# Exchanged query rows by DMA instead of by a second projection, and the rotation of one query part spread over seven places

### What does this kernel compute?

```
q = (x @ Wq).reshape(b, n, N_HEADS, HEAD_DIM)
...
xr = x.reshape(b, n, h, p, half, 2)
x1, x2 = (xr[..., 0], xr[..., 1])
out = jnp.stack([x1 * cos - x2 * sin, x1 * sin + x2 * cos], axis=-1)
...
logits = jnp.einsum('bqhd,bkhd->bhqk', q, k) * scale
```

### What does the change do?

The projection by `wq2` and the load of `wq2` are gone, so `q_half` and `q_out` run once for each half and k. The exchanged rows are written by two DMAs from `qr` (64 partitions of 2 KB each): in half 0 ACT issues them behind its copy, in half 1 SP does, ahead of its loop over the units. The semaphore `k_stored` is split in three, and each query part waits for the store of its own key part. `store_q(0, 1)` moves behind the loads of the experts' weights for q = 3. DVE's rotation of half 1, which was seven operations in place (2, 7), becomes one operation a place, from (2, 7) to (3, 5).

```diff
+            def swap_rows(half, k):
+                sp.wait_ge(S("q_out"), 2 * half + k + 1)
+                for n in range(2):
+                    sp.dma_start(tmpq_of[half][n:P:2, k, :], qr[1 - n:P:2, k, 512 * half:512 * half + 512])\
+                      .then_inc(S(f"q_swapped{k}"), 16)
...
-            store_q(0, 1)
             sp.wait_ge(S("tw_stored"), 64)
             for n in range(3):
                 load_tw(3, n)
+            store_q(0, 1)
...
             load(wout, "wout", "ld_heads")
+            for k in range(2):
+                swap_rows(1, k)
             for u in range(LAG, UNITS):
...
-                else:
-                    pe.wait_ge(S("q_out"), 1)
-                    q_half(0, 1, 0, 4)
...
-                if f < 2:
-                    q_half(0, f, 1, 2 + f)
+                if f == 0:
+                    q_half(0, 1, 2)
...
-                if 0 <= job < 6:
+                if 0 <= job < 4:
...
             if n == 0:
-                eng.wait_ge(S("k_stored"), 288)
-                eng.wait_ge(S("q_out"), 4 * half + 2 * k + 2)
+                eng.wait_ge(S("q_out"), 2 * half + k + 1)
+                eng.wait_ge(S(f"q_swapped{k}"), 32 * (half + 1))
...
             if n == 3:
+                eng.wait_ge(S("k_stored0"), 96)
                 done(eng.tensor_copy(parts[:, 0, k, hs], q), 0)
...
+                act.activation(qr[:, k, 512 * half:512 * half + 512], bank(at), ACT.Copy).then_inc(S("q_out"), 1)
+                if half == 0:
+                    act.wait_ge(S("q_out"), k + 1)
+                    for n in range(2):
+                        act.dma_start(tmpq_of[0][n:P:2, k, :], qr[1 - n:P:2, k, 0:512])\
+                           .then_inc(S(f"q_swapped{k}"), 16)
...
             def side(s, i):
-                if (s, i) == (LAG, 7):
-                    rotate(v, link, 1, 0)
+                n = 8 * (s - LAG) + i - 7
+                if 0 <= n < 7:
+                    rotate_step(v, link, 1, 0, n)
```

More of the change, by code:

```diff
@@ L367, in store_k @@
                         sp.dma_start(kd[16 * k:16 * k + 16, c, a, :, :], parts[:, c, k, :])\
-                          .then_inc(S("k_stored"), 16)
+                          .then_inc(S(f"k_stored{c}"), 16)
             store_bc(0)
@@ L400, in _ @@
                     load(wq1[:, :, :], "wq1", "ld_late")
-                    load(wq2[:, :, :], "wq2", "ld_late")
             load_c(SCANS - 1)
@@ L404, in _ @@
             load_tw(2, 2)
+            def swap_rows(half, k):
[3 more added lines that the diff above has]
+                      .then_inc(S(f"q_swapped{k}"), 16)
             store_k(1)
             store_k(2)
-            sp.wait_ge(S("k_stored"), 288)
+            for c in range(3):
+                sp.wait_ge(S(f"k_stored{c}"), 96)
             def load_k(u):
@@ L728, in turn_m, with q_half @@
                 m.then_inc(S("m_turned"), 1)
-            def q_half(half, n, k, at):
+            def q_half(half, k, at):
                 for kk in range(2):
-                    m = pe.matmul(bank(at), (wq1, wq2)[n][:, kk, P * k:P * k + P],
+                    m = pe.matmul(bank(at), wq1[:, kk, P * k:P * k + P],
                                   xnT[:, kk, 512 * half:512 * half + 512], start=(kk == 0), stop=(kk == 1))
@@ L738, in early_maxima @@
                 if n == 0:
-                    pe.wait_ge(S("q_out"), 4)
+                    pe.wait_ge(S("q_out"), 2)
                 maxima(n)
@@ L756, in _ @@
                         pe.wait_ge(S("n2_out"), 2)
-                        pe.wait_ge(S("ld_late"), 16 * 9)
-                        q_half(0, 0, 0, 4)
+                        pe.wait_ge(S("ld_late"), 16 * 8)
+                        q_half(0, 0, 4)
                     if f < 2:
@@ L832, in turn_maxima @@
                 elif s == LAG + 1:
-                    pe.wait_ge(S("q_out"), 8)
+                    pe.wait_ge(S("q_out"), 4)
                 else:
@@ L933, in side @@
                     if job > 2:
-                        pe.wait_ge(S("q_out"), 4 + job - 2)
+                        pe.wait_ge(S("q_out"), job)
                     if job < 2:
@@ L937, in side @@
                     else:
-                        q_half(1, job % 2, (job - 2) // 2, 7)
+                        q_half(1, job - 2, 7)
             def probs1(u, g, kt, at):
@@ L1040, in rotate_step @@
             if n == 5:
+                eng.wait_ge(S("k_stored1"), 96)
                 done(eng.tensor_copy(parts[:, 1, k, hs], q), 1)
             if n == 6:
+                eng.wait_ge(S("k_stored2"), 96)
                 eng.tensor_tensor(parts[:, 2, k, hs], q, parts[:, 1, k, hs], ALU.subtract)\
@@ L1077, in turned_out, with q_out @@
                 act.activation(xnT[:, k, 512 * half:512 * half + 512], bank(at), ACT.Copy).then_inc(S("n2_out"), 1)
-            def q_out(half, n, k, at):
-                act.wait_ge(S("q_proj"), 4 * half + 2 * k + n + 1)
-                if half == n == k == 0:
+            def q_out(half, k, at):
+                act.wait_ge(S("q_proj"), 2 * half + k + 1)
+                if half == k == 0:
                     act.wait_ge(S("k_parts"), 6)
-                dst = tmpq_of[half][:, k, :] if n else qr[:, k, 512 * half:512 * half + 512]
-                act.activation(dst, bank(at), ACT.Copy).then_inc(S("q_out"), 1)
+                act.activation(qr[:, k, 512 * half:512 * half + 512], bank(at), ACT.Copy).then_inc(S("q_out"), 1)
[4 more added lines that the diff above has]
+                           .then_inc(S(f"q_swapped{k}"), 16)
             def m_out(u, at):
@@ L1325, in _ @@
                     if q == 2 and f == 10:
-                        q_out(0, 0, 0, 4)
+                        q_out(0, 0, 4)
                 if q < 2:
@@ L1333, in _ @@
                     key_cast(3)
-                if q == 2:
-                    q_out(0, 1, 0, 4)
                 act.preload_act_table_set(LN_EXP)
@@ L1350, in _ @@
                     second_weight(3)
-                if f < 2:
-                    q_out(0, f, 1, 2 + f)
+                if f == 0:
+                    q_out(0, 1, 2)
             act.preload_act_table_set(LN_EXP)
@@ L1396, in side @@
                     turned_out(1, job, 7)
-                if 2 <= job < 6:
-                    q_out(1, job % 2, (job - 2) // 2, 7)
+                if 2 <= job < 4:
+                    q_out(1, job - 2, 7)
             for s in STEPS:
```

### Where does the old version spend its time?

One profiled execution on the slowest core, in us unless ns is written; L12 is line 12 of the kernel. 1 busy time (PEld: TensorE's weight loads), 2 busy tenths in 40 slices (PEclk: granted clock), 3 DMA queues, 4 the chain that ended last, 5 costly groups with the idle time before them and its releaser, 6 DMA issues. The chain is left out here.

```text
span 495.1 us, 7871 instructions
## 1 busy us (share of the span) xinstructions
PE 455.1 (92%) x2799; PEld 289.1 (58%) x2808; DVE 369.5 (75%) x671; ACT 271.8 (55%) x522; POOL 198.0 (40%) x210
## 2 busy tenths in 40 slices
PE   4749999899999999999998999999999889998996
PEld 1413447567765876687865556666664546555653
DVE  3799976998799899855787688888738584567624
ACT  2998985448466556242114667777564514343363
POOL 3435945999669945633454171000011000200010
PEclk9878978999999999999998999999999999999999
DMA  8837631563256316777579346550007800292011
GB/s 252 204 119 214 209 109 53 142 179 127 77 121 194 112 43 162 232 242 146 133 130 135 98 99 123 99 99 3 2 22 131 107 3 4 64 156 37 3 44 44
DMA packets 64609, 55.35 MB, mean 112 GB/s; under 512 B 5952, under 2 KB 53296, under 8 KB 64560
## 3 DMA queue, kind: packets, MB, share of 16 engines
q1 hardware_dynamic: 63708, 54.84, 46.4%
q10 hardware_dynamic: 864, 0.03, 0.1%
HBM read 45.48 MB, written 9.08 MB: 110 GB/s over the span
## 5 line engine op out<-in xcount | busy, mean ns | idle before, releaser
L1758 DVE TENSOR_REDUCE mx<-psum 128x2 f32<-128x512 f32 (+1 forms) x192 | 117.0, 643 | 31.3 <-PE psum L717 15.3
L1411 ACT ACTIVATE area<-psum 128x1024 f32<-128x1024 f32 x96 | 90.6, 952 | 65.6 <-PE psum L981 34.7
L1480 POOL TENSOR_TENSOR area<-area 128x1024 f32<-128x1024 f32 x31 | 73.9, 2388 | 41.3 <-DVE psum L1663 26.4
L675 PE MATMUL psum<-xnT,area 128*128 128x256 f32 x352 | 83.6, 386 | 1.1 <-DVE area L1807 1.1
L675 PEld LDWEIGHTS psum<-xnT,area 128*128 128x128 f32 x352 | 66.7, 193 | 17.5 <-issue 7.7
L1663 DVE TENSOR_TENSOR_SCAN psum<-psum,area 128x1024 f32<-128x1024 f32 x32 | 73.3, 2289 | 2.0 <-ACT psum L1181 1.6
L586 PE MATMUL psum<-heads_w,ident 128*128 128x512 f32 x128 | 63.4, 618 | 4.5 <-DVE heads_w L1677 4.1
L1549 POOL TENSOR_SCALAR mr<-mx 128x32 f32<-128x32 f32 x12 | 2.9, 242 | 144.5 <-issue 86.4
L1181 ACT ACTIVATE psum<-area,negA 128x255 f32<-128x255 f32 x128 | 52.9, 461 | 0.0
L717 PE MATMUL psum<-area 72*128 72x256 bf16 x256 | 48.3, 275 | 2.4 <-DVE mx L1758 1.3
L695 PE MATMUL psum<-area 128*128 128x256 f32 x176 | 42.5, 380 | 0.5 <-DVE area L1809 0.5
(11 more groups left out here) (241 smaller groups left out, 702.4 us busy)
## 6 DMA issues: line engine op xcount, KB each, us to landing
area<-bcd SPq DMA_DIRECT2D x64, 256.0 KB, 3.6
kd<-parts SPq DMA_DIRECT2D x18, 256.0 KB, 3.7
area<-kd SPq DMA_DIRECT2D x8, 576.0 KB
area<-qd SPq DMA_DIRECT2D x24, 192.0 KB
area<-q2d SPq DMA_DIRECT2D x8, 384.0 KB
area<-twd SPq DMA_DIRECT2D x14, 128.0 KB, 3.3
qd<-parts SPq DMA_DIRECT2D x12, 128.0 KB, 2.4
q2d<-parts SPq DMA_DIRECT2D x12, 128.0 KB
```

The lines of the kernel that those rows point to most:

```text
L675: m = pe.matmul(psum[:, 6 + g % 2, L * n:L * n + L], gate_up_w[:, 4 * f + 2 * n + k, :], xnT[:, k, L * q:L * q + L], start=(k == 0), stop= ...
L1411: act.activation(Pb[2 * (g % 2) + kt][:, 0:2 * wide].rearrange("p (a b) -> p a b", a=2), psum[:, 2 + 2 * kt:4 + 2 * kt, 0:wide], ACT.Exp, ...
L1480: pool.tensor_tensor(dBu[i % 2], w[i // PAIRS].unsqueeze(1).to_broadcast([P, 2, 2, L]), Bs[i % BCR].unsqueeze(2).to_broadcast([P, 2, 2, L] ...
L1758: v.tensor_reduce(mx[:, u % 2, qt, h:h + 2], psum[:, jj, 0:2 * w].rearrange("p (j k) -> p j k", j=2), AX.X, ALU.max).then_inc(S("max"), 1)
```

### How long did it take before?

| | |
|---|---|
| median of three runs | 496.55 us |
| the profiled execution, its own time | 497.29 us |
| its span in the profile | 495.1 us |
| PE busy | 455.1 us (92%) |
| DVE busy | 369.5 us (75%) |
| ACT busy | 271.8 us (55%) |
| POOL busy | 198.0 us (40%) |
| mean granted clock of PE | 0.968 |

### Did it help?

Change in run time: +2.4%.

The changed kernel takes 509.12 us (median of three runs, 507.41 to 511.65) where the kernel before takes 496.55: 12.6 us more, ratio 1.0245, 95% interval 1.0208 to 1.0283. The forecast was 496.6 us, within 493.3 to 499.0.

What follows compares the result with a forecast made beforehand. The prediction took PE to bound the kernel where the change acts (200 to 235 us), with DVE nearly full in half 1. Its terms, -3.8 us and +3.9 us, summed to about 0: 496.6 us, range 493.3 to 499.0.

Steps and rivals of the forecast that it cites:

- close up in half 0: Half 0: PE closes up over two removed projections, as DVE reaches its rotation late and POOL's has slack; -3.8 us.
- step 3: Half 1: the spread rotation's last six operations, about 3.6 us, lengthen it; its end stays near 299 us.
- the rotation end at 295.5 to 296.5 us: Half 1: DVE's spread rotation ends in place (3, 5) at 295.5 to 296.5 us, before at 286.25 us.
- unit 4 start at 303 us: Half 1: behind the later rotation, store and load, unit 4 starts at about 303 us instead of 299.13, +3.9 us.
- half 0's failed gain: Half 0: it was to keep its gain, two projections less on PE, -3.8 us.
- the sum: Whole kernel: -3.8 us in half 0 and +3.9 us at unit 4's start, about 0, so 496.6 us.
- put at 4.5: Unit 4's load: an estimated 4.5 us until its first logits can start, behind about 2.3 us for the last store.
- half 0's sign: Half 0: the exchange and two projections less make the kernel faster, -3.8 us.
- strongest way to slower: DVE's reductions and rotation wait for each other through two PSUM banks; rotation ends 2 us later still, time 498.7 us.

### Why was the prediction wrong?

The main cause of the 12.6 us is that the rotation of half 1's first query block, spread as one operation a place, ends too late for the unit that needs it. Its parts (the three bf16 pieces of the rotated queries) are stored, and unit 4's queries loaded from the store, only behind its last operation (300.77 us; before, 286.25). PE stood idle for 5.92 us ahead of unit 4's first logits and was then granted half its clock from about 309 us to beyond 320 us. Spreading alone, put into the kernel before, cost 11.2 us. With unit 4's load made independent of the rotation, the changed kernel fell from 509.12 to 499.61 us; that kernel loads as many query rows, but those of another batch, so it computes something else. So 9.5 of the 12.6 us hang on that load. About 3 us are left, near the 3.3 us that the exchange and the moved store cost in half 0 alone. Of the 9.5 us, about 4.5 us (4.3 in the times, 4.65 in the traces) is the low clock: with PE kept busy through the wait by six matmuls whose result is not used, the step behind it took 13.30 us instead of 17.95, and the kernel 504.82 us.

Point by point:

- The prediction had PE close up in half 0 with two projections less, -3.8 us. This was the first step that failed. With the exchange by DMA and the moved store in half 0 alone, and half 1 as before, the kernel took 500.44 us, 3.3 us more than before, which is 7.1 us off this term. The step looked at the engines and not at the queue behind them: unit 0's load was already what came next, and it did not move forward with PE. The twelve key stores took 10.41 us to issue in the changed kernel, beside ACT's exchange, and 8.94 us before; unit 0's load was issued at 226.88 us instead of 224.29 (1.1 us of it beyond the 1.5 us by which that execution was late anyway), and PE waited 2.4 us for it, where before it did not wait. Then the store of the second query block, moved behind the experts' weight loads, was issued at 251.44 us instead of 235.24, unit 2's load at 255.80 instead of 249.03, and PE waited another 1.6 us at unit 2. Of these 6.8 us the weight loads ahead of the store were already 3.4 us late (242.44 instead of 239.02), 1.5 us of it by the execution; the rest is the store and its landing. That the moved store makes this second wait is read from the traces; no run put it back alone, so how the 3.3 us divide between the exchange and the moved store stays open.
- It had step 3 (the eight places of the attention's loop ahead of unit 4) grow by the rotation's 3.6 us, so that its end stays near where it was. This held. With the load out of the way, unit 4's first logits came 20.8 us behind the second projection of half 1, against 20.9 us before with two projections more.
- It had the rotation end at 295.5 to 296.5 us, and unit 4 start at 303 us instead of 299.13, +3.9 us. The mechanism was right and the size was not: unit 4 started at 309.40 us, +10.3 us. The rotation itself lasted 14.7 us (286.09 to 300.77), as counted. But it began 4.35 us late, 1.5 us by that execution's earlier clock and 2.8 us by half 0's failed gain, and from its end to the first logits it took 8.6 us where the sum had 6.8: the load alone 6.3 us, put at 4.5. That estimate had no row behind it; before, the same load had 6.7 us (292.47 to 299.13) and PE did not wait for it.
- Missing from the sum was the clock. An idle time was counted once, as its length. In the traced execution it cost almost twice that: 5.9 us, and 4.65 us in the next step at 1.2 GHz. No term of the sum stood for it, and it made the miss together with half 0's sign.
- Its strongest way to slower was DVE's reductions and rotation waiting for each other, 498.7 us. What came was the wait for the load, which had been counted as +3.9 us and balanced by a gain that did not exist.

Undoing the spreading does not save the change: with the rotation in one place it took 503.06 us, 6 us more than before. With the exchange in half 1 alone and the rotation in one place it took 499.61 us, 2.5 us more than before. PE idled 4.77 us behind DVE's rotation and then ran at half clock; the two projections that the change takes away had filled that time. Their 3.9 us of busy time were worth nothing on the path: PE went on 1.0 us later than before, as DVE's last subtraction took 1.63 us instead of 0.69 beside POOL's rotation, and the next step took 15.07 us instead of 13.26.

The Trainium skill, page "DMA: Bandwidth & Descriptors", section "Queues, rings and completion order", says that SP's and ACT's queues each have one ring on every one of the same 16 DMA engines, and that an engine takes turns between the queues it has work for. The traces agree: the exchange on ACT's queue came at 210.65 us, while SP's twelve key stores were under way, and their issue went from 8.94 us (first row, before) to 10.41 us (second row, after).

```profile
205.74 8.94 SPq L367 DMA_DIRECT2D kd<-parts  x12
```

```profile
206.93 10.41 SPq L367 DMA_DIRECT2D kd<-parts  x12
```

It took 8.94 to 9.44 us in the three kernels without the exchange in half 0, and 10.32 to 10.64 us in the five with it. With the exchange in half 0 alone, two exchange DMAs issued at 226.94 us beside SP's query loads released POOL only at 235.87 us.

### What carries over to other kernels?

An operation that PE does in a time in which it would wait anyway costs nothing, and one that keeps PE busy through another engine's work can be worth more than its own time; before removing it, look at what PE would wait for next, and at whether the DMA chain behind that has slack. Spreading a short serial chain over the places of a busy loop shortens no work and moves its last operation, so the first consumer of its result, with store and load between, is where it must be judged. Count an idle time of PE of about 5 us for more than its length, as half clock can follow it: the next step, 13.3 us before, grew by 1.8 us behind an idle time of 4.77 us (exchange in half 1 alone), by 2.6 us behind 5.61 us (the rotation spread in the kernel before) and by 4.65 us behind 5.92 us (the change).

### What did the runs show of the hardware?

- After an idle of 4.77 us (exchange in half 1 alone) and of 5.92 us (the change), PE was granted 0.50 of its clock behind it; with matmuls in the second of these idle times the clock stayed 1.00, with the same wait for the load. In 4 us windows, the first case had 0.50 and then 0.94, the other 0.51, 0.50 and 0.50 and then 0.78.
- Where operations of DVE and POOL ran at the same time in the rotations of half 1, one of them or both often took longer. DVE's addition took 1.79 us in the changed kernel and 0.69 us before; its last subtraction took 1.63 us, and 0.69 before, in the change with the rotation in one place and in the kernel with the exchange in half 1 alone. In the changed kernel POOL's first multiplication took 1.76 us instead of 1.27 beside one of DVE's that kept its 0.68 us. The addition:

```profile
289.97 1.27 POOL L1039 TENSOR_TENSOR xn<-xn,sinT 128x512 f32<-128x512 f32 x1
290.00 1.79 DVE L1041 TENSOR_TENSOR k1T<-k1T,xn 128x512 f32<-128x512 f32 x1
...
291.32 1.59 POOL L1041 TENSOR_TENSOR k1T<-k1T,xn 128x512 f32<-128x512 f32 x1
```

The Trainium skill, page "GPSIMD Engine Reference", section "1. Specifications", says that GpSimd shares its SBUF interfaces with VectorE, and that they contend when a DVE instruction has two SBUF inputs. This addition has two, and the trace agrees.
